# Summing messages with the one-hot as the stationary operand, and turning the sums a stage later

## What was changed

In the edge stage the one-hot of a tile becomes the stationary operand and all 256 message columns the moving one: two products a turn in place of four. The sums now lie in `agg` with the nodes on the partitions. So the node stage transposes them on TensorE, 128 columns at a time, and ScalarE writes the turned blocks back to their place in `agg`, before the product with `w2` reads them. That product moves behind the transposes of the unit six steps back, and VectorE's step behind it moves behind `sums`.

```diff
 # edge stage, TensorE
                     for k in range(G2):
-                        for q in range(2):
-                            c = k * H + q * D
-                            last = pe.matmul(psA[b % 2][:, c:c + D], h[b % 2][:, k, q * D:(q + 1) * D],
-                                             oh[b % NB][:, k, :], start=True, stop=True)
+                        last = pe.matmul(psA[b % 2][:, k * H:(k + 1) * H], oh[b % NB][:, k, :], h[b % 2][:, k, :],
+                                         start=True, stop=True)
                     last.then_inc(s_C[b], 1)
...
 # node stage, TensorE
+            def sums_turned(u):
+                b0, n = UNITS[u]
+                for c in range(2):
+                    q = turn[u, c]
+                    wait(pe, s_Tc, q - 1)
+                    for k in range(n):
+                        last = pe.transpose(psT[q % 2][:, k * P:(k + 1) * P], agg[:, b0 + k, c * D:(c + 1) * D], S.ident[:])
+                    last.then_inc(s_T, 1)
+
             def heard(u):
                 b0, n = UNITS[u]
                 wait(pe, s_mc, u)
                 for q in range(2):
+                    pe.wait_ge(s_Tc, turn[u, q] + 1)
                     last = pe.matmul(psM[:, 0:n * P], w2[:, q, :], agg[:, b0:b0 + n, q * D:(q + 1) * D],
...
                 if s + 1 < NU:
                     turned(turn[s + 1, "x"], *UNITS[s + 1])
-                    heard(s + 1)
+                    sums_turned(s + 1)
                 if j >= 0:
                     pe.wait_ge(s_n, j + 1)
                     turned(turn[j, "n"], *UNITS[j])
+                if s + 1 < NU:
+                    heard(s + 1)
                 if s < NU:
                     grown(s)
...
 # node stage, ScalarE
+            def sums_old(u):
+                b0, n = UNITS[u]
+                for c in range(2):
+                    q = turn[u, c]
+                    act.wait_ge(s_T, q + 1)
+                    act.activation(agg[:, b0:b0 + n, c * D:(c + 1) * D],
+                                   psT[q % 2][:, 0:n * P].rearrange("p (k e) -> p k e", k=n), ACT.Copy).then_inc(s_Tc, 1)
...
                 if s + 1 < NU:
                     old(s + 1)
+                    sums_old(s + 1)
...
 # node stage, VectorE
+                if s < NU:
+                    sums(s)
                 if s + 1 < NU:
                     heard(s + 1)
-                if s < NU:
-                    sums(s)
```

More of the change, by code:

```diff
@@ L1312, in node1_phase @@
         tab = S.tab_2.rearrange("(k p) d -> p k d", p=P)
-        turn = {(0, "x"): 0}
+        turn = {(0, "x"): 0, (0, 0): 1, (0, 1): 2}
         for s in range(NU + LAG):
             if s + 1 < NU:
-                turn[s + 1, "x"] = len(turn)
+                for c in ("x", 0, 1):
+                    turn[s + 1, c] = len(turn)
             if s >= LAG:
@@ L1411, in _ @@
             turned(0, *UNITS[0])
+            sums_turned(0)
             heard(0)
@@ L1463, in _ @@
             old(0)
+            sums_old(0)
             for s in range(NU + LAG):
```

## What the kernel has to compute

```python
msg_in = concatenate([x[src], x[dst], edge_attr_50])
h = silu(msg_in @ msg_W1 + msg_b1)                  # 200000 x 256
messages = h @ msg_W2 + msg_b2
aggregated = segment_sum(messages, dst)             # 12500 x 128
u = silu(concatenate([x, aggregated]) @ upd_W1 + upd_b1)
x = layernorm(x + x + u @ upd_W2 + upd_b2)
```

## Baseline

| what | value |
|---|---|
| time, median of 3 runs | 13732.87 us (13711.35 to 13739.74) |
| span of the profiled execution | 16179.3 us |
| edge stage, 6829 to 9938 us of the span | 3109 us; PE busy 2579, DVE 1863, ACT 971, POOL 1565 us; granted clock 0.99 |
| node stage, 9938 to 10232 us of the span | 294 us; PE busy 236, DVE 113, ACT 119 us; granted clock 0.87 |

### One profiled run, no edit

The page is one execution under the profiler, slowest core; times in us unless marked ns, Lnnn a source line. Parts: engine busy times, 40 slices in busy tenths (PEclk is TensorE's granted clock), DMA queues, the critical chain, the costliest instruction groups (busy, mean ns, idle before and its releaser), DMA issues. The chain is left out here.

```text
span 16179.3 us, 247413 instructions
## 1 busy us (share of the span) xinstructions
PE 9474.0 (59%) x54753; PEld 7569.9 (47%) x54950; DVE 8173.1 (51%) x20048; ACT 4346.6 (27%) x13907; POOL 9110.9 (56%) x9951
## 2 busy tenths in 40 slices
PE   4555555533333368788888888666666675333333
PEld 2244444433333357677777776444444464222223
DVE  6666666633333346565656564555555543333334
ACT  6522222210000035433333333333333332000001
POOL 9866666666666643455545552455555523666664
PEclk9977777766666689899999999777777766555555
DMA  4022222222222258555555554111111121111113
GB/s 162 8 40 40 41 40 40 40 57 66 65 65 65 63 172 281 176 155 154 156 152 156 154 155 104 43 41 40 41 41 41 41 27 47 43 42 42 43 43 49
DMA packets 2004067, 1307.23 MB, mean 81 GB/s; under 512 B 1477267, under 2 KB 1755599, under 8 KB 2003970
## 3 DMA queue, kind: packets, MB, share of 16 engines
q1 hardware_dynamic: 1679682, 604.85, 15.9%
q0 software_dynamic: 324288, 701.18, 15.3%
HBM read 939.12 MB, written 372.83 MB: 81 GB/s over the span
## 5 line engine op out<-in xcount | busy, mean ns | idle before, releaser
L1113 POOL DMA_INDIRECT edge_fs<-tab_a,edge_ix x1664 | 1572.7, 945 | 1611.2 <-DVE edge_ix L1210 1118.7
L2059 POOL DMA_INDIRECT edge_ys<-tab,edge_ix x1664 | 1577.6, 948 | 1388.0 <-ACT edge_dl L2050 837.2
L1605 POOL DMA_INDIRECT edge_sv<-tab,edge_ix x1664 | 1622.8, 975 | 1298.4 <-ACT edge_dl L1620 790.8
L465 POOL DMA_INDIRECT records<-place_pl,place_place x1568 | 1577.7, 1006 | 1030.2 <-issue 990.1
L642 POOL DMA_INDIRECT by_src<-send_row,send_pl x1664 | 1661.9, 999 | 837.6 <-issue 828.3
L2103 PE MATMUL edge_psA<-edge_ys,edge_oh 128*128 128x128 f32 x3328 | 861.4, 440 | 1731.1 <-DVE edge_oh L2083 720.6
L2103 PEld LDWEIGHTS edge_psA<-edge_ys,edge_oh 128*128 128x128 f32 x3328 | 740.9, 328 | 1851.6 <-DVE agg L2092 1310.8
L735 PE MATMUL send_psX<-x_res,send_ohT 128*128 x3328 | 702.4, 377 | 1527.3 <-DVE send_ohT L679 1237.7
L1720 PE MATMUL edge_psA<-edge_oh,edge_m 128*128 128x128 f32 x6656 | 1137.2, 335 | 476.5 <-issue 273.2
L1257 PE MATMUL edge_psH<-edge_fd,edge_ohT 128*128 128x256 f32 x3328 | 1065.0, 402 | 526.3 <-ACT edge_eT L1237 238.4
L735 PEld LDWEIGHTS send_psX<-x_res,send_ohT 128*128 128x128 f32 x3328 | 612.4, 275 | 1583.9 <-issue 1583.6
(11 more groups left out here) (345 smaller groups left out, 24103.4 us busy)
## 6 DMA issues: line engine op xcount, KB each, us to landing
edge_fd<-tab_b SPq DMA_DIRECT2D x1664, 128.0 KB
max_row<-by_src SPq DMA_DIRECT2D x392, 256.0 KB
running<-max_back POOLq DMA_DIRECT2D x392, 256.0 KB
records<-count_tmpl SPq DMA_DIRECT2D x64, 858.0 KB
send_pl<-records SPq DMA_DIRECT2D x416, 132.0 KB
edge_pl<-records SPq DMA_DIRECT2D x832, 50.0 KB
place_pl<-in_edge_attr SPq DMA_DIRECT2D x390, 100.0 KB
by_src<-send_row,send_pl POOLq DMA_INDIRECT x1664
```

What stands on the lines that cost most here:

```text
L465: pool.indirect_dma_start(S.records[:], bass.IndirectOffsetOnAxis(ap=place[b][:, k:k + 1], axis=0), pl[b][:, k, :], None, bounds_check=bou ...
L1113: pool.indirect_dma_start(rows[b % len(rows)][:, k, :], None, table[:], bass.IndirectOffsetOnAxis(ap=ix[b][:, k:k + 1], axis=0)).then_inc( ...
L1605: pool.indirect_dma_start(sv[b % NSV][:, k, :], None, S.tab_2[:], bass.IndirectOffsetOnAxis(ap=ix[b % NSV][:, k:k + 1], axis=0)).then_inc( ...
L2059: pool.indirect_dma_start(ys[b][:, k, :], None, table, bass.IndirectOffsetOnAxis(ap=ix[b][:, k:k + 1], axis=0)).then_inc(s_got[b], 16)
```

## Measured

The kernel needs nearly the same time, 0.35% more.

The changed kernel takes 13776.02 us (median of 9 runs, 13758.85 to 13785.58), against 13732.87 us before (9 runs, 13711.35 to 13740.02): a ratio of 1.0035, 95% interval 1.0026 to 1.0043. It is 43 us slower.

The account below looks back on a forecast made before the run. In the edge stage no engine is full and most turns wait behind the sums; the node stage's growth lies on TensorE's in-order queue. 44 - 15 = 29 us more gives 13,762 us, between 13,700 and 13,805.

Parts of the forecast that it names:

- three cases: Whole kernel, outcome against the kernel before: chances 0.18 faster, 0.38 within 0.2%, 0.44 slower.
- the edge stage's term: Edge stage, 832 turns: four passes of 256 columns save 0.03 us a turn, 25 us, of which 15 counted.
- The node stage, predicted at 44 us: Node stage, 25 units: eight transposes and two evictions lengthen each by about 1.8 us, 44 us in all.
- the three evictions as the chain that holds the product: Node stage unit: three evictions in a row, 10053.76 to near 10055.6, precede the product with the second message weight.
- the wait behind them: Edge stage: next turn's first product waits, 222 us for ScalarE's eviction and 184 us with no releaser shown.
- The way to not slower: Edge stage: halved loads and instructions shorten its VectorE and ScalarE loop by 83 us, leaving 13,694 us.

## Afterwards

### Why the prediction was right, with one term too large

**The outcome.** The prediction was 13,762 us, 29 us more, in a range of 13,700 to 13,805; measured were 13,776 us, 43 us more (ratio 1.0035, 1.0026 to 1.0043). Slower was the likeliest of its three cases, and the range held the time. The 14 us by which it was off are the edge stage's term, 15 us less, which did not come.

**The main cause.** The node stage, which now has to turn the sums, is 43 us longer: from the edge stage's last addition to the next stage's first load it takes 291.4 us (8722.1 to 9013.5 us of the changed kernel's trace), against 248.6 in the kernel with the old node stage and the edge change (8677.0 to 8925.6). With the node change alone the kernel was slower by a ratio of 1.0039 (1.0025 to 1.0053); with the edge change alone by nothing (1.0001, 0.9992 to 1.001).

**The node stage, predicted at 44 us.** The sum was right. It had the product with the second message weight start late because three evictions stand in a row before it, with the eight transposes, 0.11 us each, inside that time: 1.8 us a unit. An ordinary unit grew by 1.60 us, from 8.71 to 10.30. With the eight transposes alone and no eviction a unit took 9.58 us, so they are 0.88 us, or 19.9 us over the 24 distances from the first unit to the last, as predicted.

The other 24.5 us came with the evictions, but for the most part not as the prediction told it.

- It had the three evictions as the chain that holds the product. In an ordinary unit the larger part was a bank instead: node rows, first half and second half are three sets of transposes for two banks, so the third waits until the first has been emptied. A bank of its own for the third set brought the unit from 10.30 to 9.91 us. Putting the evictions ahead of ScalarE's silu instead took only 0.14 us off, and moving the third eviction to VectorE, beside the extra bank, none. In the first six units, which have no transposes of an earlier unit, the extra bank took nothing off (9.02 us with and without it): there the evictions do hold the product, as predicted.
- It missed that the units are not alike. In four of them the evictions also stand behind a switch of ScalarE's function table, 1.28 us: three took 11.36 us, and the first took 13.77. Over the unit with the transposes alone that is 1.8 us each for the three and 4.2 us for the one. With the old node stage the same units are all 8.71 us: the table loads stand in ScalarE's list there too, and cost TensorE nothing.
- Of the 2.4 us between the one and the three, 0.8 is a longer wait (2.28 against 1.45 us: the norm that stands ahead of the switch starts later there, as VectorE's reciprocal for it comes 1.46 us after the unit's first product in place of 0.57). The other 1.6 us are TensorE's clock. After that stand it was granted at 0.50, the lower of its two levels, for at least 3.2 us, and the same work took 4.34 us in place of 2.76.

These extras are why 1.60 us in an ordinary unit still add up to what 1.8 us everywhere would; that the two agree so closely is luck.

The Trainium skill, "ScalarE activation tables: per-element evaluation and per-set limits", section "What a function is on this engine", puts two functions of different sets one table load of 1283 ns apart; the trace agrees, 1.28 us each time.

**The edge stage, predicted at 15 us less.** This is the term that failed. The argument held, that the columns stay the same and that time taken from the sums is given back in the wait behind them; the size did not, nor what the wait is mostly for. Per turn the sums went from 0.89 us (eight passes at 0.111) to 0.87 (four at 0.217, from a row of four that takes 1.03 us with 0.38 for its last), and none of it reached the end: with the edge change alone the kernel took 3 us more, interval 11 less to 14 more. The stage took 2652 us with two products and 2649 with four. The 15 us was a guess at the share of turns that do not wait, from waits counted in an execution whose edge stage took 3109 us; what reached the time is nil within that interval.

The prediction named ScalarE's eviction for much of that wait. It ends 0.75 us after the sums begin in either kernel, while the next turn's first product begins a median of 1.06 us after them with four products and 1.07 with two. In most turns (637 and 675 of 830) it begins within 0.1 us of the last completion signal of a transfer, that of the target nodes' rows, which comes after the eviction and is issued without waiting for the sums of that turn. That this transfer is the cause is read from the traces; no run changed it.

The Trainium skill, "Perfetto Trace Analysis", section "Matmuls", calls larger matmuls more efficient than smaller ones where possible. The trace agrees for the passes themselves, 0.87 us against 0.89 for the same columns, and shows that it need not reach the time.

**The way to not slower.** The prediction gave the edge stage 83 us if half the loads and instructions shortened its loop through the other engines. The interval of the run with the edge change alone excludes that.

### What to carry to other kernels

A product whose end is followed by a wait can be made shorter for nothing: look in the timeline at what the next product starts on, and at whether the distance to it depends on the one to be shortened. Check the name that a list of waits gives against the time at which that work ended; here the engine named had mostly been done, and a transfer came last. Work that is moved to a later stage is priced there by its engine time and by what it makes wait; count the sets of transposes of one unit against the banks they share, and look for a unit in which the evicting engine has something rare in its list. The Trainium skill, "Perfetto Trace Analysis", section "Matmuls", has the rule for the banks: independent groups should rotate through different PSUM banks so that emptying one overlaps the matmuls of the next. The trace agrees: a third bank was worth 0.39 us of a 10.30 us unit.

### What the runs showed of the hardware that was not expected

A float32 pass of 256 columns takes 0.22 us and one of 128 columns 0.11, with a weight load for every pass. Halving the number of weight loads (6,656 to 3,328 in the traces) at the same number of columns gave 0.03 us a turn, so at these sizes the loads were nearly hidden already.

TensorE's clock can fall in the middle of a stage that is otherwise busy. After a stand of 2.28 us it was granted at 0.50 in place of 1.0, which cost 1.6 us. After a stand of 1.93 us it fell in one run and stayed at 1.0 in another, so the length of the stand alone does not tell.

A load of ScalarE's function table, 1.28 us, cost nothing where no other engine waited for ScalarE, and 1.06 us a unit where TensorE waited for an eviction behind it (11.36 against 10.30 us).
